# Layer 0's routed feed-forward: sorted copy by scatter against a token list with per-slot gathers

### What does this kernel compute?

```python
def _L0_ffn_ref(x, router_w, router_b, w1, b1, w2, b2):   # 8 experts, 128 -> 2 x 512 -> 128
    logits = jnp.einsum('bsd,de->bse', x, router_w) + router_b
    top1 = jnp.argmax(jax.nn.softmax(logits, axis=-1), axis=-1)
    out = jnp.zeros_like(x)
    for i in range(8):
        h = jnp.einsum('bsd,df->bsf', x, w1[i]) + b1[i]
        a, g = jnp.split(h, 2, axis=-1)
        y = jnp.einsum('bsh,hd->bsd', a * jax.nn.sigmoid(g), w2[i]) + b2[i]
        out = out + jnp.where((top1 == i)[..., None], y, 0.0)
    return out
# stream: x = x + 0.5 * ffn(layernorm(x))
```

### Which lines change?

- Layer 0's weights and constants are loaded once and stay in SBUF through both feed-forwards and the attention between them (`L0Weights`). The factor 0.5 on the weights moves to the copy of the turned hidden rows; the output bias, cut into three bf16 terms, is added by one more bf16 matmul in each slot.
- A record of a token now has 136 floats: x, the six layer-norm sums, the reciprocal deviation, and the shift (`nmr`). All records are stored to `x_dram` early in the stage, behind a zero row for empty places.
- The sorted rows are not scattered. A token's place is split into slot and lane; one-hot tiles of both are multiplied on TensorE (32 accumulated bf16 matmuls of 78 columns), which gives for each slot the list of the 128 token numbers. Each slot gathers its records by an indirect DMA, eight slots ahead of the scatters; ScalarE normalises the gathered rows where it copied sorted ones.
- A slot adds its result to the gathered x, takes the sums, and scatters whole records to `y_dram`; after the last scatter they are loaded into place. The adds and sums at the end of the stage are gone. There are 39 slots.
- The sigmoid waits for the g half alone; the loops over chunks are unrolled.

The core of the diff (the signals, tiles and set-up of constants are left out):

```diff
+        self.fields = sb("fields", [P, TILES, D + 8])
+        self.x = self.fields[:, :, 0:D]
+        self.sums = self.fields[:, :, D:D + 6]
+        self.rstd = self.fields[:, :, D + 6]
+        self.nmr = self.fields[:, :, D + 7]
...
+        self.x_dram = nc.dram_tensor("x_dram", (TOKENS + 1, D + 8), F32, kind="Internal").ap()
+        self.y_dram = nc.dram_tensor("y_dram", (TOKENS + 1 + (TILES + 7) * P, D + 8), F32, kind="Internal").ap()
...
-def l0_ffn(core):
+def l0_ffn(core, held, load):
-    SLOTS = TILES + EXPERTS
+    LEAD = 8
...
         @block.sync
+            if load:
...
+                sp.dma_start(w1[:, :, :], w["L0_ffn_w1"].rearrange("e d f -> d e f")).then_inc(w_loaded.sem, 16)
...
+            sp.wait_ge(nmr_ready.sem, nmr_ready.past(0))
+            sp.dma_start(x_dram[1:TOKENS + 1, :].rearrange("(p t) d -> p t d", p=P), core.fields[:, :, :]).then_inc(x_stored.sem, 16)
+            if load:
+                sp.dma_start(w2[:, :, :, :], w["L0_ffn_w2"].rearrange("e (a p) n -> p e a n", p=P)).then_inc(w_loaded.sem, 16)
+                for e in range(EXPERTS):
+                    sp.dma_start(b1[:, e, :], w["L0_ffn_b1"][e].partition_broadcast(P)).then_inc(w_loaded.sem, 16)
...
-                sp.dma_start(sorted_dram[n * few * P:(n + 1) * few * P, :].rearrange("(a p) d -> p a d", p=P),
-                             pad[:, n * few:(n + 1) * few, :]).then_inc(rows_zeroed.sem, 16)
-            sp.wait_ge(scattered.sem, 16 * TILES)
...
             sp.wait_ge(stored.sem, 16 * SLOTS)
             for q in range(4):
-                sp.dma_start(core.all_xn[:, q * 8:(q + 1) * 8, :],
-                             sums_dram[q * 8 * P:(q + 1) * 8 * P, :].rearrange("(t p) d -> p t d", p=P)).then_inc(loaded_back[q].sem, 16)
+                sp.dma_start(core.fields[:, q * 8:(q + 1) * 8, :],
+                             y_dram[1:TOKENS + 1, :].rearrange("(p t) d -> p t d", p=P)[:, q * 8:(q + 1) * 8, :]).then_inc(loaded_back.sem, 16)
...
         @block.gpsimd
-            for t in range(TILES):
-                pool.indirect_dma_start(sorted_dram, bass.IndirectOffsetOnAxis(ap=pos_i[:, t:t + 1], axis=0),
-                                        sent[:, t, :], None).then_inc(scattered.sem, 16)
+            pool.wait_ge(x_stored.sem, 32 if load else 16)
+            pool.wait_ge(ids_ready.sem, 1)
+
+            def gather(i):
+                if i >= 2:
+                    pool.wait_ge(gathered[i % 2].sem, 16 * (i // 2))
+                pool.indirect_dma_start(xg[:, i, :], None, x_dram,
+                                        bass.IndirectOffsetOnAxis(ap=ids[:, i:i + 1], axis=0)).then_inc(gathered[i % 2].sem, 16)
+
+            for i in range(LEAD):
+                gather(i)
+            pool.wait_ge(to_ready.sem, 1)
             for i in range(SLOTS):
+                if i + LEAD < SLOTS:
+                    gather(i + LEAD)
                 pool.wait_ge(y_kept.sem, y_kept.past(i))
-                pool.indirect_dma_start(sums_dram, bass.IndirectOffsetOnAxis(ap=sent[:, i, D:D + 1].bitcast(U32), axis=0),
-                                        pad[:, i, 0:D], None).then_inc(stored.sem, 16)
+                pool.indirect_dma_start(y_dram, bass.IndirectOffsetOnAxis(ap=to_ids[:, i:i + 1], axis=0),
+                                        xg[:, i, :], None).then_inc(stored.sem, 16)
...
         @block.vector
+            dve.tensor_scalar(parts_i[:, 0, :], pos_i[:, :], 7, None, ALU.arith_shift_right)
+            dve.tensor_scalar(parts_i[:, 1, :], pos_i[:, :], P - 1, None, ALU.bitwise_and)
...
+            dve.tensor_tensor(slot_hot[:, :, :], parts[:, 0, :].unsqueeze(2).to_broadcast([P, TILES, SLOTS]),
+                              held.count[:, 0:SLOTS].unsqueeze(1).to_broadcast([P, TILES, SLOTS]),
+                              ALU.is_equal).then_inc(slots_hot.sem, 1)
+            dve.drain()
+            dve.tensor_tensor(slot_id[:, :, 1, :], slot_hot[:, :, :],
+                              held.after[:, :].unsqueeze(2).to_broadcast([P, TILES, SLOTS]), ALU.mult).then_inc(tile_ids.sem, 1)
+            for t in range(TILES):
+                last = dve.tensor_scalar(lane[:, t, :], held.count[:, :], parts[:, 1, t:t + 1], None, ALU.is_equal)
+                if t % CT == CT - 1:
+                    last.then_inc(lane_ready.sem, 1)
+            dve.wait_ge(listed.sem, 1)
+            dve.tensor_copy(id_part[:, :], ha[:, 1, 0:SLOTS])
+            dve.drain()
+            dve.scalar_tensor_tensor(ids[:, :], id_part[:, :], float(TILES), ha[:, 1, SLOTS:2 * SLOTS],
+                                     ALU.mult, ALU.add).then_inc(ids_ready.sem, 1)
...
+            def add(i):
                 dve.wait_ge(y_done.sem, y_done.past(i))
+                xi = xg[:, bass.ds(i, 1), 0:D]
+                dve.tensor_tensor(xi, yp[:, 0:P].unsqueeze(1), xi, ALU.add).then_inc(y_taken.sem, 1)
+
+            def sums(i):
+                dve.drain()
+                dve.bn_stats(xg[:, bass.ds(i, 1), D:D + 6], xg[:, bass.ds(i, 1), 0:D]).then_inc(y_kept.sem, 1)
...
-            for q in range(4):
-                dve.wait_ge(loaded_back[q].sem, 16)
-                for c in (2 * q, 2 * q + 1):
-                    xc = rows(core.x, c * CT, CT)
-                    dve.tensor_tensor(xc, xc, rows(core.all_xn, c * CT, CT), ALU.add)
-                    dve.drain()
-                    new_sums_dve(dve, core, c)
...
         @block.scalar
+                act.activation(xs[:, u, :], xg[:, one, 0:D], ACT.Identity,
+                               bias=xg[:, one, D + 7:D + 8], scale=xg[:, one, D + 6:D + 7]).then_inc(xs_ready.sem, 1)
...
-            act.wait_ge(w_loaded.sem, 16 * (2 + 2 * EXPERTS))
-            act.activation(w2[:, :, :, :], w2[:, :, :, :], ACT.Copy, scale=0.5)
-            act.activation(b2[:, :, :], b2[:, :, :], ACT.Copy, scale=0.5).then_inc(halved.sem, 1)
+            act.wait_ge(slots_hot.sem, 1)
+            act.activation(slot_id[:, :, 0, :], slot_hot[:, :, :], ACT.Copy, scale=held.part[:, 0:1]).then_inc(part_ids.sem, 1)
...
         @block.tensor
+            for t in range(TILES):
+                if t % CT == 0:
+                    pe.wait_ge(lane_ready.sem, lane_ready.past(t // CT))
+                last = pe.matmul(ha[:, 1, 0:2 * SLOTS], lane[:, t, :], slot_id[:, t, :, :].rearrange("p a n -> p (a n)"),
+                                 start=t == 0, stop=t == TILES - 1)
+            last.then_inc(listed.sem, 1)
...
             def down(i, u):
+                pe.matmul(yp[:, 0:P], held.ones_b[:, :], b2[:, bass.ds(e, 1), :], start=True, stop=False)
                 for f in range(HB):
...
+        with stage(nc) as kept:
+            held = L0Weights(core, kept)
+            l0_ffn(core, held, True)
+            l0_attn(core)
+            l0_ffn(core, held, False)
```

More of the change, by code:

```diff
@@ L227, with __init__ @@
 HW = DH + 1
-def l0_ffn(core):
+class L0Weights:
+    def __init__(self, core, s):
+        w = core.w
+        self.EXPERTS, _, self.WIDE = w["L0_ffn_w1"].shape
+        self.HID = self.WIDE // 2
+        self.HB = self.HID // P
+        self.SLOTS = TILES + self.EXPERTS - 1
+        self.wr = s.sb("wr", [P, self.EXPERTS])
+        self.rb = s.sb("rb", [P, self.EXPERTS])
+        self.w1 = s.sb("w1", [P, self.EXPERTS, self.WIDE])
+        self.b1 = s.sb("b1", [P, self.EXPERTS, self.WIDE])
+        self.w2 = s.sb("w2", [P, self.EXPERTS, self.HB, P])
+        self.b2 = s.sb("b2", [P, self.EXPERTS, P], BF16)
+        self.ones_b = s.sb("ones_b", [P, P], BF16)
+        self.earlier = s.sb("earlier", [P, P])
+        self.ones = s.sb("ones", [P, P])
+        self.rev = s.sb("rev", [P, self.EXPERTS])
+        self.count = s.sb("count", [P, P], BF16)
+        self.part = s.sb("part", [P, 1])
+        self.after = s.sb("after", [P, TILES], BF16)
+        self.first = s.sb("first", [P, self.SLOTS])
+        self.spare = s.sb("spare", [P, self.SLOTS])
+        self.zero = s.sb("zero", [P, self.EXPERTS, TILES])
+def l0_ffn(core, held, load):
     nc, w = core.nc, core.w
-    EXPERTS, _, WIDE = w["L0_ffn_w1"].shape
-    HID = WIDE // 2
-    HB = HID // P
-    SLOTS = TILES + EXPERTS
+    EXPERTS, WIDE, HID, HB, SLOTS = held.EXPERTS, held.WIDE, held.HID, held.HB, held.SLOTS
     I32 = mybir.dt.int32
+    FIELDS = D + 8
+    LEAD = 8
+    wr, rb, w1, b1, w2, b2 = held.wr, held.rb, held.w1, held.b1, held.w2, held.b2
     with stage(nc) as s:
         ln_signals(s, 1)
[L241 to L257, removed]
         logits = s.sb("logits", [P, TILES, EXPERTS])
@@ L270, in l0_ffn @@
         pos = s.sb("pos", [P, TILES])
-        pos_i = s.sb("pos_i", [P, TILES], U32)
+        pos_i = s.sb("pos_i", [P, TILES], I32)
+        parts_i = s.sb("parts_i", [P, 2, TILES], I32)
+        parts = s.sb("parts", [P, 2, TILES])
+        lane = s.sb("lane", [P, TILES, P], BF16)
+        slot_hot = s.sb("slot_hot", [P, TILES, SLOTS], BF16)
+        slot_id = s.sb("slot_id", [P, TILES, 2, SLOTS], BF16)
+        id_part = s.sb("id_part", [P, SLOTS])
```

(176 more changed lines are left out.)

103 lines of the change are left out of this document (45 added, 58 removed).

### What does the profiler show before the change?

How to read it: one execution, slowest core, us unless ns; L and a number is a source line. 1 busy time by engine, 2 the same in 40 slices (tenths; PEclk the granted TensorE clock), 3 DMA queues, 4 the chain that set the end, 5 groups by cost and what they waited for, 6 DMA issues and landing times. The chain is left out here.

```text
span 3348.9 us, 45143 instructions
## 1 busy us (share of the span) xinstructions
PE 2403.8 (72%) x13128; PEld 1597.5 (48%) x13129; DVE 1590.5 (47%) x3638; ACT 1083.1 (32%) x2400; POOL 849.2 (25%) x759
## 2 busy tenths in 40 slices
PE   2696945953647361098799971495999879889998
PEld 2463533633635360087466650494444435544554
DVE  3466943675257527933333349634111267761110
ACT  1342312422223121064344431263222135563222
POOL 4323433223611361077100010384000112200000
PEclk9997957985578555599899985697999878999999
DMA  7101062033522356066200013265000043310000
GB/s 202 54 20 30 1 171 59 19 97 84 113 56 77 81 109 182 1 132 136 58 1 1 1 38 92 52 144 138 0 0 0 19 100 78 83 43 26 0 0 25
DMA packets 316644, 211.22 MB, mean 63 GB/s; under 512 B 64711, under 2 KB 300171, under 8 KB 313963
## 3 DMA queue, kind: packets, MB, share of 16 engines
q1 hardware_dynamic: 282731, 177.16, 19.5%
q0 software_dynamic: 33792, 32.57, 5.9%
HBM read 147.94 MB, written 61.12 MB: 62 GB/s over the span
## 5 line engine op out<-in xcount | busy, mean ns | idle before, releaser
L159 POOL TENSOR_TENSOR rstd<-ln_t,power 128x4 f32<-128x4 f32 (+1 forms) x96 | 96.9, 1021 | 636.3 <-DVE ln_t L152 635.9
L2286 DVE TENSOR_TENSOR x<-x,s_y 128x512 f32 (+1 forms) x16 | 11.0, 688 | 496.8 <-PE s_y L2365 496.8
L2350 PE MATMUL s_z<-s_ha,s_wt_h 128*128 128x512 f32 x512 | 222.4, 592 | 0.0
L2357 PE MATMUL s_z<-s_hb,s_wt_h 128*128 128x512 f32 x512 | 222.3, 592 | 0.0
L1897 PE MATMUL s_hu<-s_xgt,s_w 128*128 128x128 f32 x768 | 195.3, 399 | 1.7 <-ACT s_xgt L1837 0.9
L2576 DVE TENSOR_REDUCE s_mx<-s_sa 128x2 f32<-128x512 f32 x256 | 167.1, 685 | 61.3 <-PE s_sa L2729 59.9
L2657 ACT ACTIVATE s_e<-s_sc 128x512 f32<-128x512 f32 x256 | 149.6, 599 | 123.9 <-PE s_sc L2745 122.4
L1897 PEld LDWEIGHTS s_hu<-s_xgt,s_w 128*128 128x128 f32 x768 | 186.7, 327 | 3.0 <-issue 3.0
L188 PE MATMUL s_tp<-ident,xn 128*128 128x128 f32 x352 | 71.5, 339 | 152.1 <-DVE xn L178 148.1
L1883 PE MATMUL s_lp<-ident,s_posf 48*128 48x48 f32 x2 | 0.6, 312 | 233.6 <-DVE s_prob L1765 233.6
L1706 POOL DMA_INDIRECT s_xg<-rows_dram,s_from_i x96 | 95.8, 998 | 269.2 <-DVE s_to_i L1769 240.5
(11 more groups left out here) (406 smaller groups left out, 5687.6 us busy)
## 6 DMA issues: line engine op xcount, KB each, us to landing
s_w<-in_L_ffn_W_dram SPq DMA_DIRECT2D x96, 256.0 KB
s_kx<-k_dram SPq DMA_DIRECT2D x16, 576.0 KB
s_qx<-q_dram SPq DMA_DIRECT2D x48, 192.0 KB
s_w<-in_L_ffn_w_dram SPq DMA_DIRECT2D x2, 4096.0 KB, 14.4
s_b<-in_L_ffn_b_dram SPq DMA_DIRECT2D x16, 512.0 KB, 7.1
acc_dram<-s_zero SPq DMA_DIRECT2D x16, 512.0 KB, 6.2
acc_dram<-x SPq DMA_DIRECT2D x4, 2048.0 KB, 9.7
x<-acc_dram SPq DMA_DIRECT2D x16, 512.0 KB, 7.0
```

The source lines that it names most:

```text
L159: pool.tensor_tensor(core.rstd[:, tiles], core.ln_t[:, 2, tiles], core.power[:, 0:CT], ALU.pow).then_inc(s.scale_ready.sem, 1)
L2350: last = pe.matmul(z[:, o, :], wt["h1"][:, f, o * P:(o + 1) * P], ha[:, f, :], start=f == 0, stop=f == HB - 1)
L2357: last = pe.matmul(z[:, o, :], wt["h2"][:, f, o * P:(o + 1) * P], hb[:, f, :], start=f == 0, stop=f == HB - 1)
```

### How fast was the old version?

| | |
|---|---|
| median of 3 runs | 3355.54 us (3344.76 to 3358.28) |
| profiled execution: its own time, its span | 3350.59 us, 3348.9 us |
| TensorE matmul busy | 2403.8 us (72%) |
| VectorE / ScalarE / GpSimd busy | 1590.5 / 1083.1 / 849.2 us |
| mean granted TensorE clock | 0.837 of full speed |
| DMA moved | 211.22 MB, mean 63 GB/s |

### What did the forecast say?

The prediction took TensorE, busy 19.20 of 20 us, to bound the slot loop, with idle gaps around it. Its terms, 73 + 18 + 6 - 8, gave 89 us less: 3266 us, between 3238 and 3300.

### What happened to the run time?

Faster: a run takes 3.5% less time than it did.

The changed kernel takes 3235.72 us, the median of 4 runs (3228.57 to 3243.08), where the kernel before took 3352.93 us over 4 runs (3344.76 to 3358.28): a ratio of 0.965, 95% interval 0.962 to 0.9685, or 117 us less. The profiled execution took 3228.57 us with a span of 3226.8 us.

A forecast was written before the change was run, and what follows sets the result against it.

The forecast's parts named there:

- The main cause: Between the tokens' places and the first sorted rows: scatters, zeroing and table load give way to a list, 73 us less.
- The step that failed: In the slot loop: a short bf16 matmul on TensorE, perhaps 0.15 us in each of 39 slots; 8 us lost in all.
- The gap after the change: From the tokens' places to the first rows: 17 us estimated where 52 and 55 stood.
- a one-hot compare in bf16: In making the token list: 32 compares, each no more than 0.37 us; at most 12 us, more likely 8.
- The way to the places: Chunks ahead of the routing: no more waiting for GpSimd's clearing and copies, perhaps 3 us each, 6 in all.
- The end of the stage: Behind the slot loop: loads stay, adds and sums go, some 8 to 10 us less, 18 us in both.
- The strongest way to the other side: Slot loop paced by indirect DMAs: 5 us a slot, 125 us more, about 3390 us; slower at 0.02.

### Why the time fell, and why the prediction was too high

The forecast was 3266 us, between 3238 and 3300; measured were 3235.7 us, 2 us below the range.

**The main cause was right.** Of the 116 us that the two feed-forwards lost (89 were forecast), 81 us lie between the moment when the tokens' places are known and the first slot: 52.4 and 55.5 us before, 13.8 and 13.5 after. What filled that gap was GpSimd issuing 32 scatters one after the other, 1.265 us each: with every scatter issued twice in the old kernel, the gap grew by 40.9 and 40.8 us and the time to 3430.9 us. The rest of the first old gap was 6.5 us of waiting for the zeroing (10.0 us in the second feed-forward) and 5.4 us of the last landing and the load of the table, by the trace. The change replaces all this by 9.9 us of list and 3.9 us from the finished list to the first rows, because a slot needs only its own gather, and the gathers of later slots run beside the slots. Keeping the weights, the other part of the change ahead of the loop, did nothing: with the weights loaded again in the second feed-forward, that stage took 202.0 us instead of 201.8.

**The step that failed: the extra matmul of each slot lands on the engine that bounds the loop.** The change adds a short matmul for the output bias to every slot. The prediction read TensorE's 19.2 busy of 20 us as the limit of the slot loop, laid a price of 0.15 us on each of 39 slots, and gave the loops 8 us more in all. (By its own figures, 39 times 0.15 less one slot of 3.4 us, it would have been 5; the 8 is the middle of its range of 2 to 6 a loop.) They became 9.1 us shorter, and these 17 us are most of the 27 us by which the gain in the parts was underrated. Four runs show where the reading went wrong:

- The old loop was not at TensorE's limit. With nothing but the gate's split put into it, a slot fell from 3.42 to 3.15 us, and only then was TensorE busy 33.3 of 33.3 us. Before, VectorE stood 0.50 us in each slot waiting for the sigmoid and 0.73 us waiting for TensorE, and TensorE in turn waited for VectorE's adds in every second slot (3.5 us in 26 slots). The split, by which the sigmoid waits for one half of the hidden row alone, was listed as part of the change, and the prediction priced it at nothing.
- In the changed loop the limit is VectorE. It is busy only 70% of the time, but it waits for no other engine: the rest of its time lies between its own instructions, 0.63 to 0.93 us ahead of the first bias add and 0.19 us ahead of the sums. Leaving the bias matmul out of TensorE changed nothing (slots of 3.59 and 3.29 us with and without it), while leaving the sums out of VectorE brought the slot down from 3.44 to 3.27 us, where VectorE waits 0.96 us a slot for TensorE, which is busy 32.7 of 32.7 us.
- The layer-norm sums, which the change moves from the end of the stage into the slots, would have been dear; the prediction laid no price on them there. With the split undone, the changed kernel takes 3283.5 us, 48 us more, and a slot 3.95 us: the sums and their drain cost 0.48 us on VectorE, and the split takes 0.50 us off the same engine. So the slot time stayed (3.42 to 3.44 us). Each loop became 4.6 us shorter, mainly by one slot fewer (3.4 us) and, as the first loop shows, by a shorter start (5.4 instead of 6.5 us from the first rows to the first bias add) and 0.6 us in the last slots, against some half a microsecond of small losses.

The Trainium skill, in "Trainium Kernel Development and Optimization", Performance Expectations, calls matmul busy time a bad metric for how close a kernel is to its roofline, since matmuls are pipelined. This case agrees: TensorE was busy 96% of the old loop, and yet 0.27 us of 3.42, or 8%, could be taken from the slot without taking work from TensorE. The Trainium skill, in "Perfetto Trace Analysis", Identifying the Most-Contended Engine, takes the engine with the highest occupancy as the one to work on, but judges TensorE by its useful share of peak or by the busy share of its weight loads and not by matmul busy time. By the weight loads this picks VectorE in the changed loop (70 to 73% busy, weight loads 64 to 66%), as the runs do. It picks VectorE just as well in the loop without the sums (69.5% against 67.9%), where VectorE waits for TensorE; there the measurement decides, and the waits tell the two loops apart where the shares do not.

**Terms that were mis-sized.** The gap after the change is 13.7 us where 17 were estimated (7.6 us in both stages): a one-hot compare in bf16 took 0.165 us (5.29 us for 32) where 0.25 was assumed, and the first rows were used 2.8 us after the gather was issued. The way to the places lost 4.9 us a stage instead of 3 (3.8 us in both). In the old kernel a clearing of 4.4 us on GpSimd ran beside the first eight normalising instructions of VectorE, which took 6.6 us together, one of them 4.5 us alone; without that clearing they take 3.6 and 2.1 us. The Trainium skill, in "SBUF — State Buffer", Who interferes with whom, says that VectorE in a two-port mode and GpSimd contend for a shared pair of SBUF ports, which the first to issue holds for its whole instruction. One instruction held about as long as the clearing lasts agrees with it, but no run here separates the lock from the other waits, or tests that the clearing is the whole of the 4.9 us. The end of the stage was right in size, 8.1 us each where 8 to 10 were forecast, by the trace: the adds and sums are gone and the load stays. (The old sums ended at 270.9 us, not at about 269 as the prediction read.)

**The strongest way to the other side did not come.** A loop paced by gathers, each held for the landing of the one two before, was feared at 5 us a slot. In the changed loop ScalarE, which reads the gathered rows, waits in the trace for nothing but the gate's bias, and GpSimd is busy 18.6 of 32.7 us. Gathering eight slots ahead is enough; whether fewer would do was not tried.

### What carries over to other kernels?

A serial run of indirect DMAs between two phases cost its issue time in full here, 1.27 us for each of 32; gathering per slot, with the list made ahead, lets all but the first of them run beside the work. Before work is moved into a loop, or a price laid on its busiest engine, ask of each engine what it waits for and not how busy it is: here the engine that waited for no other set the pace, though 30% of its row was empty, and one that was 96% busy was still held by another's wait. And read every part of a change for what it does to that engine: here a reordering that took a wait of 0.50 us for the sigmoid out of each slot paid for all the sums that were moved into the loop (0.48 us).

### What did the hardware show beyond that?

- In layer 0's feed-forward, before and after, indirect DMAs cost GpSimd nearly the same whether they scatter or gather and whether a row has 516, 512 or 544 bytes: mostly 0.94 to 1.0 us busy (medians 0.96 to 0.98, single ones up to 1.46) and 0.30 us to the next where nothing holds them. In the two loops that TensorE paced (the changed one without sums, the old one with the split alone) the same scatters took 1.18 and 1.15 us; the cause stays open.
- Slots in the loop alternate (3.59 and 3.29 us in the changed loop), and the gap of 0.93 instead of 0.65 us ahead of the first add comes once in each pass of two slots; in the slots behind the loop, which are written out, that gap is 0.47 to 0.49 us and the distance between scatters falls to 2.95 to 3.12 us, though VectorE has the same five instructions there. That the loop instruction costs these 0.3 us fits, but no run tests it.
- Where TensorE paces the loop, a slot takes 3.27 us with the bias matmul (the changed loop without sums) and 3.155 without (the old loop with the split alone): 0.11 us apart, half of the 0.22 us that the matmul's row shows. That this is the matmul's price is not shown, since the two loops differ in more.
- The stages that the change doesn't touch took 2641.6 us in the profiled execution after and 2648.1 before, and up to 2655 in the runs here, so differences of single executions under 15 us say little; the slot loop of one kernel repeats within about 1 us.
